# A graph network on one core: query rows ordered early, middle projection fused, and ScalarE instead of SyncE handing over gathered chunks

## The diff under test

In the first layer the query rows are gathered in sorted order, while the first graph's neighbour table is built, into a buffer in memory; five plain loads issued by ScalarE bring them in at the start of the layer. VectorE releases the slots before it sets its state. In all layers the hand-over of chunks moves from SyncE to ScalarE, which hands over chunk k + 1 before it makes the exponents of chunk k, and the lists are loaded one block earlier. The projection between the second and third layer runs inside the second layer's block, group by group of five tiles.

```diff
-def attend(nc, c, g, name, heads, own, own_table, table, width, out_table, qk, bias_row=None, begin=None):
+def attend(nc, c, g, name, heads, own, own_rows, table, width, out_table, qk, bias_row=None, begin=None, onward=None):
...
             @block.sync
-                with sp.Fori(1, full) as i:
-                    next_block(i, i * (16 * ROUNDS))
-                with sp.Fori(full, blocks) as i:
-                    next_block(i, i * (16 * TAIL_ROUNDS) + full * (16 * (ROUNDS - TAIL_ROUNDS)))
...
             @block.gpsimd
-                if own_table is not None:
-                    gather_own(range(early), own_in)
                 gather_block(0, ROUNDS)
-                if own_table is not None:
-                    gather_own(range(early, NT), own_rest)
...
+                if onward is not None:
+                    for t in range(NT):
+                        pool.wait_ge(taken, t + 1)
+                        pool.indirect_dma_start(out=next_rows, out_offset=bass.IndirectOffsetOnAxis(ap=g.order[:, t:t + 1], axis=0),
+                                                in_=next_own[:, t, :], in_offset=None).then_inc(sent, 16)
+                    pool.wait_ge(sent, 16 * NT)
             @block.vector
+                dve.sem_inc(weighted, SLOTS)
+                dve.sem_inc(added, 3)
+                dve.sem_inc(rescaled, 2)
+                dve.sem_inc(kept, 1)
...
                     dve.wait_ge(state_set, 3)
-                dve.sem_inc(weighted, SLOTS)
-                dve.sem_inc(added, 3)
-                dve.sem_inc(rescaled, 2)
-                dve.sem_inc(kept, 1)
...
+                def take_group(k):
+                    for t in range(GROUP * k, GROUP * (k + 1)):
+                        prod_t = part[:, 2 + t % 2, 0:GW]
+                        dve.wait_ge(projected, t + 1)
+                        dve.tensor_copy(next_own[:, t, 0:HW].rearrange("p (h f) -> p h f", f=av)[:, :, 0:dh], prod_t[:, 0:D].rearrange("p (h f) -> p h f", f=dh))
+                        dve.tensor_copy(next_own[:, t, HW:TW], prod_t[:, D:GW]).then_inc(taken, 1)
...
+                    if onward is not None and k > 0:
+                        take_group(k - 1)
             @block.scalar
+                for k in range(groups if qk else 0):
+                    part_t = slice(GROUP * k, GROUP * (k + 1))
+                    act.dma_start(own[:, part_t, :], own_rows[:, part_t, :]).then_inc(own_rest if k else own_in, 16)
+
+                def hand_over(k, at, passed):
+                    act.wait_ge(gathered[k], passed)
+                    act.sem_inc(chunk_ready, 1)
+                    load_idx(act, col_of(act, at + k), k)
+
+                def weigh_block(i, rounds, passed):
                     of_act = range(dve_rounds, rounds)
+                    if handing:
+                        at = act.snap((i + 1) % LISTS * SLOTS)
+                        act.wait_ge(list_in, i * 16 + 32)
+                        act.sem_inc(list_seen, 1)
+                        hand_over(0, at, passed)
                     for k in range(SLOTS):
+                        if handing and k + 1 < SLOTS:
+                            hand_over(k + 1, at, passed)
                         n = act.snap(i * SLOTS + (k + 1))
                         act.wait_ge(shifted, n)
                         act.activation(wv[:, k, 0:rounds + 1, :, dh] if qk else exps_of(k)[:, 0:rounds + 1, :], score[:, k, 0:rounds + 1, :], ACT.Exp).then_inc(exped, 1)
...
+                    if handing:
+                        load_list(act, i + 2)
...
                     for k in range(groups):
                         act.wait_ge(biased, k + 1)
                         out = own[:, GROUP * k:GROUP * (k + 1), 0:D]
                         act.activation(out, out, ACT.Gelu).then_inc(gelued, 1)
+                        if onward is not None and k > 0:
+                            copy_group(k - 1)
...
             @block.tensor
+                if onward is not None:
+                    turn_tile(0)
+                    for t in range(NT):
+                        if t + 1 < NT:
+                            turn_tile(t + 1)
+                        multiply(t)
...
-            project(nc, c, "gap1", ga[1], None, GW, 1, a=own[0][:, :, 0:D], take_dve=take_dve,
```

More of the change, by code:

```diff
@@ L25 @@
 LISTS = 4
-SPARE = MOST_ROUNDS * (SLOTS - 1)
+SPARE = MOST_ROUNDS * 2 * SLOTS
 MAX_WIN = -(-(N_EDGES + 3 * NT + MOST_ROUNDS * (TAIL + 2 * SLOTS)) // WIN)
@@ L222, in _, with build_neighbour_table @@
                         last.then_inc(turned[i], 1)
-def build_neighbour_table(nc, c, g, x_in=None, x_rows=None):
+def build_neighbour_table(nc, c, g, x_in=None, x_rows=None, own_table=None, own_rows=None):
     ROUNDS, TAIL_ROUNDS = g.rounds, g.rounds - 1
@@ L639, in build_neighbour_table @@
                 x_loaded = [d.sem(f"x_loaded{k}") for k in range(2)]
+            if own_table is not None:
+                own_ordered, own_stored = d.sb("own_ordered", [P, 2 * GROUP, QW]), d.sem("own_stored")
+                own_fetched = [d.sem(f"own_fetched{k}") for k in range(2)]
             seq, made, valued, summed, stored = (d.sem(x) for x in ("seq", "made", "valued", "summed", "stored"))
@@ L691, in _ @@
                         pool.wait_ge(x_stored, 16 * (NT // GROUP))
+                    if own_table is not None:
+                        for k in range(NT // GROUP):
+                            first = GROUP * (k % 2)
+                            if k >= 2:
+                                pool.wait_ge(own_stored, 16 * (k - 1))
+                            for t in range(GROUP * k, GROUP * (k + 1)):
+                                pool.indirect_dma_start(out=own_ordered[:, first + t % GROUP, :], out_offset=None, in_=own_table,
+                                                        in_offset=bass.IndirectOffsetOnAxis(ap=g.order[:, t:t + 1], axis=0)).then_inc(own_fetched[k % 2], 16)
+                            pool.wait_ge(own_fetched[k % 2], 16 * GROUP * (k // 2 + 1))
+                            pool.dma_start(own_rows[:, GROUP * k:GROUP * (k + 1), :], own_ordered[:, first:first + GROUP, :]).then_inc(own_stored, 16)
+                        pool.wait_ge(own_stored, 16 * (NT // GROUP))
                 @block.scalar
@@ L791, in _ @@
                 dve.wait_ge(normed, NT)
[L794 to L916, removed]
@@ L920, in attend @@
-def attend(nc, c, g, name, heads, own, own_table, table, width, out_table, qk, bias_row=None, begin=None):
+def attend(nc, c, g, name, heads, own, own_rows, table, width, out_table, qk, bias_row=None, begin=None, onward=None):
     ROUNDS, TAIL_ROUNDS = g.rounds, g.rounds - 1
     MIN_FULL, MAX_FULL = chunk_limits(ROUNDS)
-    first_wv = 1 if qk else 0
+    first_wv, handing = 1 if qk else 0, True
     h, dh = heads, D // heads
@@ L941, in attend @@
     dve_rounds = ROUNDS - act_rounds
-    early = GROUP if qk else NT
     groups = NT // GROUP
@@ L965, in attend @@
                                "normed", "scattered", "passed", "biased", "gelued", "bias_in", "list_in", "list_seen", "den"))
+        if onward is not None:
+            next_w, next_own, next_rows = onward
+            a_t = m.sb("a_t", [P, 2, KC, P])
+            turned, copied, projected, taken, sent = (m.sem(s) for s in ("turned", "copied", "projected", "taken", "sent"))
         vectors_cleared = m.sem("vectors_cleared") if begin is not None else None
@@ L974, in blocks_of, with load_idx, col_of, load_list @@
             return full, eng.snap(full + (tails + (SLOTS - 1)) // SLOTS)
+        def load_idx(eng, col, k):
+            eng.dma_start(idx[:, k, :], g.neighbours[:, bass.ds(col, ROUNDS)]).then_inc(idx_in[k], 16)
+        def col_of(eng, at):
+            return eng.value_load(listed[0:1, bass.ds(at, 1), 1], min_val=0, max_val=MAX_COLS - ROUNDS)
+        def load_list(eng, i):
+            eng.dma_start(listed[:, bass.ds(i % LISTS * SLOTS, SLOTS), :], g.tile_of[bass.ds(i * SLOTS, SLOTS), :].unsqueeze(0)).then_inc(list_in, 16)
         with nc.Block(no_gpsimd_drain=True) as block:
@@ L978, in _ @@
             def _(sp):
[L979 to L988, removed]
                 def next_block(i, passed):
@@ L997, in next_block @@
                         sp.sem_inc(chunk_ready, 1)
-                        load_idx(col_of(at + k), k)
-                    load_list(i + 1)
+                        load_idx(sp, col_of(sp, at + k), k)
+                    load_list(sp, i + 1)
                 sure = min(SLOTS, sure_chunks(ROUNDS))
                 for k in range(sure):
-                    load_idx(k * ROUNDS, k)
-                load_list(0)
-                load_list(1)
+                    load_idx(sp, k * ROUNDS, k)
+                load_list(sp, 0)
+                load_list(sp, 1)
                 if not qk:
@@ L1012, in _ @@
                 for k in range(sure, SLOTS):
-                    load_idx(col_of(k), k)
+                    load_idx(sp, col_of(sp, k), k)
                 if begin is not None:
```

(98 more changed lines are left out.)

## What the kernel has to compute

```python
x = x + attention(layernorm(x), Wq, Wk, Wv, Wo, src, dst)    # 8 heads of 32, softmax per node over its edges
x = x + experts(layernorm(x))                                # 8 experts, top 2
h = layernorm(x)
h = gelu(gat_layer(h, W0, a_src0, a_dst0, b0, src, dst))     # 4 heads of 64
h = gelu(gat_layer(h, W1, a_src1, a_dst1, b1, src, dst))
x = x + h
x = x + shared_mlp(layernorm(x)) + gated_experts(layernorm(x))

def gat_layer(h, W, a_s, a_d, b, src, dst):
    h = (h @ W).reshape(n, 4, 64)
    e = leaky_relu(sum(h * a_s)[src] + sum(h * a_d)[dst], 0.2)
    ex = exp(e - segment_max(e, dst)[dst])
    alpha = ex / segment_sum(ex, dst)[dst]
    return segment_sum(h[src] * alpha, dst) + b
```

## Baseline

| quantity | value |
|---|---|
| median of 3 runs | 3812.98 us (3808.99 to 3820.95) |
| profiled execution, its own time | 3824.49 us |
| span of the profile | 3822.9 us |
| GpSimd busy over the span | 1683.9 us (44%) |
| VectorE busy | 2283.1 us (60%) |
| ScalarE busy | 1376.2 us (36%) |
| gathers, first layer | 444, 465.0 us busy |
| gathers, second and third layer | 888, 839.7 us busy |
| chunks, first layer | 84 with four gathers, 36 with three |
| first layer, first key gather to last product's start | 1023.1 to 1658.5 us |

### One profiled run, no edit

The page is one execution under the profiler, slowest core; times in us unless marked ns, Lnnn a source line. Parts: engine busy times, 40 slices in busy tenths (PEclk is TensorE's granted clock), DMA queues, the critical chain, the costliest instruction groups (busy, mean ns, idle before and its releaser), DMA issues. The chain is left out here.

```text
span 3822.9 us, 65772 instructions
## 1 busy us (share of the span) xinstructions
PE 2564.1 (67%) x14664; PEld 1799.8 (47%) x14665; DVE 2283.1 (60%) x6750; ACT 1376.2 (36%) x4145; POOL 1683.9 (44%) x1817
## 2 busy tenths in 40 slices
PE   7759986798545555527599994455565455556499
PEld 4447224662123333316599983243343343334387
DVE  6767998579767878955411114455556455556632
ACT  2025970369657777522144442011100211110154
POOL 0010001021277777761022227677777477777411
PEclk9569995899766768756699996677777777777799
DMA  4047000750367777731222213444444254444300
GB/s 158 24 125 183 0 3 0 183 160 33 105 176 189 202 190 206 195 103 61 65 81 80 72 45 101 98 110 110 110 110 105 65 110 111 110 111 111 77 18 18
DMA packets 255645, 393.17 MB, mean 103 GB/s; under 512 B 99808, under 2 KB 181262, under 8 KB 255318
## 3 DMA queue, kind: packets, MB, share of 16 engines
q0 software_dynamic: 95424, 287.88, 27.8%
q1 hardware_dynamic: 160150, 104.44, 10.4%
HBM read 352.01 MB, written 40.16 MB: 103 GB/s over the span
## 5 line engine op out<-in xcount | busy, mean ns | idle before, releaser
L1249 PE MATMUL gt_part<-gt_wv,all_ident 128*128 128x260 f32 x1776 | 653.1, 529 | 507.4 <-DVE gt_wv L1134 507.2
L1047 POOL DMA_INDIRECT gt_rows<-h_rows,gt_idx x888 | 839.7, 946 | 291.9 <-issue 273.2
L1249 PEld LDWEIGHTS gt_part<-gt_wv,all_ident 128*128 128x128 f32 x1776 | 437.1, 259 | 723.0 <-DVE gt_wv L1134 640.1
L1249 PE MATMUL att_part<-att_wv,all_ident 128*128 128x264 f32 x888 | 342.2, 549 | 316.0 <-ACT att_wv L1224 190.4
L1047 POOL DMA_INDIRECT att_rows<-kv_rows,att_idx x444 | 465.0, 1047 | 143.7 <-issue 139.4
L1249 PEld LDWEIGHTS att_part<-att_wv,all_ident 128*128 128x128 f32 x888 | 226.6, 268 | 431.5 <-DVE att_wv L1138 292.1
L1219 ACT ACTIVATE gt_exps<-gt_score 128x20 f32<-128x20 f32 (+1 forms) x240 | 45.5, 190 | 1031.6 <-DVE gt_score L1128 1031.6
L1224 ACT ACTIVATE att_wv<-att_rows,att_wv 128x32 f32<-128x32 f32 x1632 | 358.9, 307 | 3.9
L1134 DVE TENSOR_TENSOR gt_wv<-gt_rows,gt_exps 128x1040 f32<-128x1040 f32 (+1 forms) x240 | 280.0, 1167 | 0.9 <-ACT gt_exps L1219 0.6
L1107 DVE TENSOR_TENSOR gt_prod<-gt_rows,gat_own 128x16 f32<-128x16 f32 (+1 forms) x240 | 41.8, 174 | 372.8 <-SPq L997 363.5
L1530 PE MATMUL ex_up<-ex_xe,ex_w 128*128 128x128 f32 x1760 | 207.3, 276 | 12.8 <-DVE ex_xe L1494 12.8
(11 more groups left out here) (510 smaller groups left out, 5328.4 us busy)
## 6 DMA issues: line engine op xcount, KB each, us to landing
ex_w<-in_W SPq DMA_DIRECT2D x16, 1024.0 KB, 7.4
ixbs_parts_bc<-key_parts_s SPq DMA_DIRECT2D x14, 1024.0 KB
ixbs_parts_bc<-key_parts_s SPq DMA_DIRECT2D x28, 512.0 KB, 6.5
ixbd_parts_bc<-key_parts_d SPq DMA_DIRECT2D x14, 1024.0 KB, 6.2
ixbd_parts_bc<-key_parts_d SPq DMA_DIRECT2D x28, 512.0 KB, 6.9
gt_rows<-h_rows,gt_idx POOLq DMA_INDIRECT x888, 2.8
att_rows<-kv_rows,att_idx POOLq DMA_INDIRECT x444, 3.8
y_rows<-ex_y POOLq DMA_DIRECT2D x55, 128.0 KB
```

What stands on the lines that cost most here:

```text
L1047: pool.indirect_dma_start(out=rows[:, k, r, :], out_offset=None, in_=table, in_offset=bass.IndirectOffsetOnAxis(ap=idx[:, k, r:r + 1], axi ...
L1249: last = pe.matmul(part[:, k, 0:h * av], c.ident[:, :], wv[:, k, first_wv + r, :, :].rearrange("p h f -> p (h f)"), start=(r == 0), stop=( ...
```

## Timing with the edit

Change in run time: +0.54%.

The changed kernel takes 3837.74 us (median of 10 runs, 3832.59 to 3841.48) against 3816.45 us for the kernel before (10 runs, 3808.41 to 3827.39). The ratio is 1.0054, 95% interval 1.0041 to 1.0067: 0.5% slower, some 21 us.

| stretch | before, us | after, us | difference |
|---|---|---|---|
| up to the last product table of the second graph | 1007.7 | 1006.1 | -1.6 |
| first layer, from there to the first gather of the next stage | 697.6 | 706.7 | +9.1 |
| from there to the last scatter ahead of the second layer | 683.9 | 686.6 | +2.7 |
| second layer, to its first gather | 12.8 | 8.9 | -3.9 |
| second layer, first gather to first normalisation | 567.5 | 567.8 | +0.3 |

What follows compares the result with a forecast made beforehand. It took GpSimd as the bound in all three layers. The first layer came out even (35 and 25 us saved, 38 and 22 added), the other two saved 20: 3813 - 20 = 3793 us, range 3745 to 3845.

Steps and rivals of the forecast that it cites:

- the start of the first layer: First layer's start: about 35 us from query gathers leaving GpSimd and early release, perhaps 25 us more from shrinking stalls.
- the full blocks: First layer, 21 full blocks: about 21.9 us each against 20.1, ScalarE taking chunk 0 after the last copies; 38 us added.
- the fused projection: Between second and third layer: counted as nothing, since copies stand between normalisations on VectorE and groups nearly run in series.
- the starts of the two later layers: Second and third layer: early release saves GpSimd's 10.2 us wait for VectorE in the third, assumed alike in the second; 20 us.
- The 35: First layer: 25 query-row gathers leave GpSimd, about 25 us, and key gathers no longer start 10.1 us late.
- the 25: First layer's start: other stalls, while SyncE issues weight loads before handing on the first chunks, shrink by about 25 us.
- Tail blocks: First layer, nine tail blocks: an estimated 2.5 us more in each, 22 us added.
- The other side: First layer: ScalarE's index load costs over 1 us a chunk, 120 chunks add about 60 us, 3850 us; slower 0.26.

## Looking back

### Why the prediction was wrong

It forecast 3793 us, 20 us saved; the kernel lost 21 us. Its two largest errors nearly cancel: the start of the first layer gained 41 us less than counted, the full blocks cost 33 us less. What remains is the fused projection, counted as nothing (10.8 us), and the starts of the two later layers, which gained 10.4 us less.

**Main cause.** Two things made the kernel slower. In the first layer, where ScalarE in place of SyncE hands gathered chunks over to VectorE, it issued the load of a list at the end of a block of four chunks and waited for that same list at the next block's first hand-over. With that load alone issued earlier, the kernel took 3807.8 us, 29.9 us less than the changed one, and at the boundary of a tail block (three gathers a chunk) the gap from the last exponent to VectorE's next product fell from 4.35 to 1.28 us. And the projection was fused with the normalisation so that its five groups ran one after another: with it alone put back into a stage of its own the kernel took 3820.7 us, 17.0 us less, of which the traces place 10.6 in the projection; the rest lies in stretches that the edit does not touch. Without ScalarE's hand-over in the first layer and with the separate projection the kernel took 3788.0 us, 0.75% less than before, so the rest of the change was a gain.

**The fused projection, counted as nothing.** The prediction described the mechanism, groups nearly in series, and set no price on it. It cost 10.8 us: 63.6 us from the first normalisation to the last scatter, against 52.8.

**The gain at the start of the first layer, 35 us and another 25.** The 35 were for 25 gathers of query rows taken off GpSimd and for the early release of the slots, the 25 an estimate for other stalls. Together it was 19.3 us: 11.7 up to the first product and 7.6 in the first block. The 25 gathers did leave GpSimd's stream, but a gather taken away shortens only what waits for GpSimd. With four slots full GpSimd stood for 7.94 us, because the first exponent came only at 1038.2 us, though its scores were ready at 1028.3: ScalarE hands over the second chunk ahead of it, and so waited for gathers that took up to 13.1 us to land.

**Full blocks, 38 us dearer.** Twenty of them (four gathers a chunk) became 5.2 us dearer. The period of before was the error: gathers of 0.95 us and 0.30 us between them, as in one chunk, gave 20.1 us for all 21 blocks, and they averaged 21.8, as their products' starts would have shown. From 1090 to 1480 us a gather took 1.069 us in the mean, and 16 of 1.37 us are 21.9 us: GpSimd held these blocks. The new period came out close, 22.1 us where 21.9 was forecast, but by luck: with the list issued earlier the wait at the boundary shrank and the period stayed at 22.0, held by the gathers, where the forecast had added it up from ScalarE's work.

**Tail blocks, 22 us dearer.** Eight of the nine became 24.5 us dearer, so the size held, by luck, and the reason fell. The prediction had ScalarE hand over the first chunk of a block only after its copies for the last chunk before. With the list loaded earlier the product starts while 0.8 us of those copies are still to run: ScalarE's sequencer goes on ahead of its engine. The block's boundary was held by the list's landing. The Trainium skill, page "Advanced Engine Details and Errata", section "Sequencer and Instruction Queues", says that the sequencer pushes engine instructions into a queue, 8 deep for ScalarE on trn2; the trace agrees that it runs ahead, with the list load issued 6 copies before the last one of a tail block and 9 before that of a full one.

**The second and third layer, 20 us saved.** They saved 9.6 us at their starts (3.9 and 5.7). The wait for VectorE, 10.2 us, went, and a wait for the first indices, which had run beside it, became the one that ended last: 4.43 us in the third layer. In between the gathers were the limit in both kernels (567.5 and 567.8 us up to the first normalisation of the second layer), so there ScalarE's hand-over cost nothing, as forecast.

**The other side.** The strongest way to a slower kernel was said to be an index load of over 1 us a chunk on ScalarE, 60 us in all (120 chunks at over 1 us would be over 120). The kernel did get slower, but by another way: an index load takes 0.345 us of ScalarE's queue (median of 120); what hurt was the list, by its landing.

### What to carry to other kernels

When a load moves to another engine, look at where its wait stands as well as at what its issue costs: a load issued at the end of a loop body and awaited at the head of the next can put its latency into each pass, and one step earlier takes it out (29.9 us here). What that is worth depends on what else holds the pass: here the eight tail blocks gained 23.6 us, the 20 full blocks, held by GpSimd's gathers, 2.0. The Trainium skill, page "DMA: Bandwidth & Descriptors", section "Rules for kernel authors", has it as "Issue the DMA early, do compute, wait on its semaphore late", and this case agrees, with 3837.7 us falling to 3807.8. Before fusing two stages, write down each engine's order of work, group by group: copies of one group between the normalisations of the next two made a pipeline into a series, 63.6 us for 52.8. And take a loop's period from its mean over many passes, not from one.

### What the hardware showed that was not expected

**The same list load is dearer to issue from ScalarE.** For the list's load (engine, operation, count, shortest/median/longest ns), after and before:

```profile
L876 ACTq DMA_DIRECT2D att_listed<-tile_of_s x30: 1231/1237/1334, 1054.0 to 1670.1; - x30
```

```profile
L988 SPq DMA_DIRECT2D att_listed<-tile_of_s x31: 259/781/853, 1013.1 to 1640.5; - x31
```

It takes 1.237 us of ScalarE's queue and 0.781 us of SyncE's; an index load costs both about the same (0.345 and 0.333 us).

**Many a gather lasts until a product of VectorE ends.** The timeline of the kernel in which SyncE hands over in the first layer:

```profile
1347.68 1.26 DVE L992 TENSOR_TENSOR att_prod<-att_rows,at_own 128x1056 f32<-128x1056 f32 x1 [1.51 <-SPq L888]
1347.73 2.03 POOL L934 DMA_INDIRECT att_rows<-kv_rows,att_idx  x1 [0.30 <-issue]
...
1348.86 0.68 DVE L1025 TENSOR_TENSOR att_wv<-att_rows,att_wv 128x512 f32<-128x512 f32 x1
```

The gather, 0.95 us as a rule, takes 2.03 us here and ends at 1349.76, just after VectorE's two products, the second of which ends at 1349.54. It is no single case: from 1090 to 1480 us of the changed kernel 62 gathers take more than 1.1 us, and each ends 0.1 to 0.4 us after such a product of the weighting (L1025); in the kernel before it is 35 of 67. There the gathers of this stretch have a mean of 1.069 us, and with SyncE handing over in the changed kernel 1.022 us. Blocks of 20.3 us and of 22 to 24 us stand side by side in both, as such overlaps come or not; that these explain all of it was not tried. The Trainium skill, page "GPSIMD Engine Reference", section "Key points", says that GpSimd shares its SBUF interfaces with VectorE, with contention where, among others, a VectorE instruction has two SBUF inputs; both products here have two, and the row agrees, with 2.03 us for 0.95.
